# GNN layer on one core: the last end three slots sooner, and one-hots summed by three halvings

### What does this kernel compute?

```python
ones = jnp.ones(src.shape[0], dtype=feat.dtype)
out_deg = jnp.maximum(jax.ops.segment_sum(ones, src, num_segments=n), 1.0)
in_cnt = jax.ops.segment_sum(ones, dst, num_segments=n)
t1 = feat @ W1
msg = t1[src] + feat[src] * feat[dst] @ W2
scale = jnp.sqrt(out_deg[src]) * jnp.sqrt(out_deg[dst])
msg = msg / scale[:, None]
agg = jax.ops.segment_sum(msg, dst, num_segments=n)
embed = jnp.where(in_cnt[:, None] > 0, t1 + agg, jnp.zeros_like(t1))
embed = embed + b
embed = jax.nn.leaky_relu(embed, negative_slope=0.01)
norm = jnp.linalg.norm(embed, axis=1, keepdims=True)
embed = embed / jnp.maximum(norm, 1e-12)
...
x = _layernorm(x + embed, axis=-1)
```

### What was edited?

Two edits, and one that makes room. The last end stands three slots sooner (496 becomes 493), so each of its steps moves ahead three slots. The reduction over eight tiles becomes three additions of halves, 8 tiles to 4, to 2, to 1, each waiting for the one ahead. The tile `iota_h` of 128 x 128 f16 lives only in the first stage now, and `hot_half` is new.

```diff
+LAST_SOONER = 3
...
-        iota_h = sb("iota_h", [P, P], F16)
...
+            iota_h = sb1("iota_h", [P, P], F16)
...
+            hot_half = sb2("hot_half", [P, TILES // 2, W], BF16)
...
+            ends[-1] = (ends[-1][0] - LAST_SOONER,) + ends[-1][1:]
             end_at = {at: n for n, (at, _, _) in enumerate(ends)}
...
                         dve.wait_ge(s_hot, g + 1)
 
-                        with nc.allow_low_precision("whole numbers up to 8"):
-                            nc.vector.tensor_reduce(hot_sum[:, g % 2, :], hot[:, g % 2, :, :].rearrange("p t w -> p w t"),
-                                                    AX_X, ALU.add).then_inc(s_hotsum, 1)
+                        nc.vector.tensor_tensor(hot_half[:, :, :], hot[:, g % 2, 0:TILES // 2, :],
+                                                hot[:, g % 2, TILES // 2:TILES, :], ALU.add).then_inc(s_half2, 1)
+                        dve.wait_ge(s_half2, g + 1)
+                        nc.vector.tensor_tensor(hot_half[:, 0:TILES // 4, :], hot_half[:, 0:TILES // 4, :],
+                                                hot_half[:, TILES // 4:TILES // 2, :], ALU.add).then_inc(s_fourth, 1)
+                        dve.wait_ge(s_fourth, g + 1)
+                        nc.vector.tensor_tensor(hot_sum[:, g % 2, :], hot_half[:, 0, :], hot_half[:, 1, :],
+                                                ALU.add).then_inc(s_hotsum, 1)
```

More of the change, by code:

```diff
@@ L629, in build @@
             s_rows = [sem(f"s_rows{q}") for q in range(RING)]
-            s_hot = sem("s_hot"); s_hotsum = sem("s_hotsum")
+            s_hot = sem("s_hot"); s_hotsum = sem("s_hotsum"); s_half2 = sem("s_half2"); s_fourth = sem("s_fourth")
             s_grp = sem("s_grp")
```

### What does the profiler show before the change?

How to read it: one execution, slowest core, us unless ns; L and a number is a source line. 1 busy time by engine, 2 the same in 40 slices (tenths; PEclk the granted TensorE clock), 3 DMA queues, 4 the chain that set the end, 5 groups by cost and what they waited for, 6 DMA issues and landing times.

```text
span 1065.4 us, 30232 instructions
## 1 busy us (share of the span) xinstructions
PE 899.2 (84%) x12472; PEld 796.6 (75%) x12472; DVE 775.8 (73%) x1586; ACT 480.2 (45%) x1221; POOL 695.9 (65%) x678
## 2 busy tenths in 40 slices
PE   3356650289999999999999999999999999999993
PEld 2245550178888888888898888888888888888882
DVE  8998979846667777767776786686776767776742
ACT  5689997423334334334333333333433433433421
POOL 3738960377777777777777777777777777777000
PEclk9995555589999999999999999999999999999997
DMA  9200004755556666665666665666666665655000
GB/s 318 67 1 2 2 1 156 254 157 159 169 169 177 176 171 172 173 176 169 177 176 168 177 178 167 178 177 171 176 171 170 172 178 168 180 159 170 23 23 18
DMA packets 68114, 155.75 MB, mean 146 GB/s; under 512 B 12006, under 2 KB 37668, under 8 KB 67972
## 3 DMA queue, kind: packets, MB, share of 16 engines
q0 software_dynamic: 40144, 123.12, 40.9%
q1 hardware_dynamic: 27828, 30.65, 8.9%
HBM read 137.69 MB, written 16.03 MB: 144 GB/s over the span
## 4 chain that ended last, share of the span: by engine, by line
PE 63%; DVE 12%; ACT 10%; POOL 7%; issue 5%; DVEq 1%; DMA 1%; POOLq 0%
PE g_ps L873 36%; PE grp_ps L836 8%; PE emb_ps L912 8%; PE win_ps L854 7%; POOL y_rows L735 7%; ACT yp L479 5%; ACT lo_hotp L473 4%; PE uvT_ps L900 2%; DVE xs L446 2%; DVE yp L432 1%; DVE lo_hot L989 1%; DVE hot_sum L950 1%; PE grp_ps L842 1%; DVE lo_hot L365 1%; DVE yp L328 1%
## 5 line engine op out<-in xcount | busy, mean ns | idle before, releaser
L735 POOL DMA_INDIRECT y_rows<-y_parts,idx_tab x616 | 587.1, 953 | 193.7 <-issue 183.1
L873 PE MATMUL g_ps<-yp,counts 128*128 128x256 bf16 (+1 forms) x4410 | 567.0, 273 | 0.0
L873 PEld LDWEIGHTS g_ps<-yp,counts 128*128 128x128 f16 x4410 | 406.8, 98 | 47.8
L768 ACT CAST counts<-win_ps 128x392 f16<-128x392 f32 x480 | 230.7, 484 | 443.8 <-PE win_ps L854 429.4
L989 DVE TENSOR_TENSOR key_hot<-iota_w,pairs 128x1568 f16<-128x1568 f16 x120 | 116.6, 971 | 175.6 <-PE win_ps L854 171.5
L854 PE MATMUL win_ps<-key_hot,lo_hot 128*128 128x98 f16 x1920 | 167.4, 210 | 48.4 <-DVE lo_hot L989 47.2
L854 PEld LDWEIGHTS win_ps<-key_hot,lo_hot 128*128 128x128 f16 x1920 | 129.6, 99 | 68.5 <-DVE lo_hot L989 48.2
L989 DVE TENSOR_TENSOR lo_hot<-iota_w,pairs 128x2048 f16<-128x2048 f16 x120 | 146.9, 1225 | 43.2 <-PE win_ps L854 42.7
L836 PEld LDWEIGHTS grp_ps<-hot,y_rows 128*128 128x128 bf16 x3696 | 103.5, 96 | 21.8 <-issue 12.4
L836 PE MATMUL grp_ps<-hot,y_rows 128*128 128x48 bf16 x3696 | 106.5, 183 | 14.3 <-DVE cnt L969 8.4
L297 POOL TENSOR_TENSOR lo_hotp<-iota_half,lo 128x2048 bf16<-128x2048 bf16 x24 | 87.8, 3691 | 26.4 <-PE step_ps L544 26.2
(11 more groups left out here) (134 smaller groups left out, 692.3 us busy)
## 6 DMA issues: line engine op xcount, KB each, us to landing
y_rows<-y_parts,idx_tab POOLq DMA_INDIRECT x616
y_parts<-yp SPq DMA_DIRECT2D x6, 1344.0 KB, 5.1
xs<-in_x_dram SPq DMA_DIRECT2D x1, 6144.0 KB
xb<-in_x_dram SPq DMA_DIRECT2D x48, 128.0 KB
out_dram<-o_sb SPq DMA_DIRECT2D x48, 128.0 KB
src_i<-in_src_t_dram SPq DMA_DIRECT2D x1, 784.0 KB, 4.7
y_parts<-yp SPq DMA_DIRECT2D x1, 768.0 KB, 4.4
y_parts<-yp SPq DMA_DIRECT2D x1, 576.0 KB, 5.6
```

The lines of the kernel that those rows point to most:

```text
L735: nc.gpsimd.indirect_dma_start(out=y_rows[:, g % RING, t, :], out_offset=None, in_=y_dram[:, :], in_offset=bass.IndirectOffsetOnAxis(ap=id ...
L768: nc.scalar.copy(counts[:, c % 2, :, i * WN:(i + 1) * WN], win_ps[:, i % 2, 0:KEYS].rearrange("p (d s) -> p s d", s=BLOCKS)).then_inc(s_cn ...
L873: last = nc.tensor.matmul(g_ps[:, c % 2, 0:n], counts[:, c % 2, s, :], yp_1[:, s, m * D:m * D + n], start=(s == 0 and m == PARTS - 1), sto ...
```

### How long did it take before?

| | us |
|---|---|
| median of 3 runs (lowest, highest) | 1066.87 (1066.28, 1067.74) |
| the profiled execution: its own time | 1067.32 |
| its span, first to last instruction | 1065.4 |
| TensorE matmuls busy | 899.2 (84%) |
| VectorE busy | 775.8 (73%) |
| ScalarE busy | 480.2 (45%) |
| GpSimd busy | 695.9 (65%) |

### Faster or slower?

Change in run time: -0.51%.

The changed kernel takes **1061.73 us** in the median of five runs (1060.48 to 1062.36), beside 1067.2 us (1066.28 to 1067.74) for the kernel before: ratio 0.9949, 95% interval 0.9938 to 0.996. The forecast was 1062.5 us, and faster.

A forecast was written before the change was run, and what follows sets the result against it. From 308 us to the last product TensorE sets the pace, losing time to VectorE; GpSimd's gathers pace up to group 9. From 1067.32: - 3.0 (halvings) + 0.5 (gathers) - 2.3 (last end) = 1062.5 us, range 1060.5 to 1065.5.

The forecast's parts named there:

- The path through `hot_sum`: At eight short TensorE waits for `cnt`, halvings save 0.38 us each, 3.0 us; the other 69 groups gain nothing.
- The gathers' term: Up to group 9, gathers meeting a halving lose 0.05 us a group: 0.5 us added, between nothing and 2.5.
- The long waits: The other eight TensorE waits for `cnt`, 0.87 us at 356.16, have no `hot_sum` ahead, so they stay.
- The last end: Behind the last product, end 48's weights start 1.44 us sooner; with the clock 1.44 or 3.17, taken as 2.3.
- I take 1042.25: Time at which `sums` of end 48 can start, its last `xb` bytes falling before 1042.25.
- `degrees` later than 1042.7 on the old time scale: Sign in the last end that the forecast is wrong: `degrees` of end 48 starting after that time.
- The clock: At end 48's weights, TensorE staying at the high level gains another 1.73 us; undecided, so the middle was taken.
- Rival 1: At the eight places TensorE finds another input just as late, so halvings bring nothing: 1065.5 us; chance 0.10.
- Rival 5: Both edits, halvings and the earlier last end, miss: 1067 us; chance 0.04.
- Rival 2: The last end gains nothing, through `xb` seen late or end 47's later `embed`: 1064.8 us; chance 0.07.
- Rival 3: A halving that comes during a gather waits for its end; 21 us at the eight places, 1086 us; chance 0.04.
- Rival 4: Every group up to 9 meets a gather at its worst, + 2.5 in place of + 0.5: 1064.5 us; chance 0.03.

The follow-up runs named there:

- the move alone: Kernel before with only the last end three slots sooner, the reduction of `hot_sum` kept: 1065.8 us, ratio 0.9986.
- copy first: Changed kernel with the copy of end 48's `uvT` put ahead of end 47's `row_norm` on ScalarE: 1059.87 us.
- extra halvings: Changed kernel with the first halving made eight more times in each of groups 0 to 9: 1062.21 us.
- its own `xb`: Changed kernel with the last `xb` in a place of its own (room of `idx_tab`) and loaded one end earlier: 1059.57 us.
- with both: Changed kernel with the last `xb` in its own place, loaded earlier, and the `uvT` copy ahead of end 47's `row_norm`: 1058.72 us.

### Why was the prediction right, point by point?

- **The path through `hot_sum`: right, and shown.** The saving at a place was taken as 0.38 us and is 0.37; eight places by 0.38 gave 3.0, and eight halved groups alone bring 3.5, of which some 0.5 are shorter long waits (their eight waits sum to 4.6 us, 5.09 before). The halvings take 262, 208 and 187 ns for a forecast 249, 199 and 174: the estimated 0.52 ns an element holds ((262 - 187) / 144 = 0.52), the fixed part is 162 and not 149 ns. The row of 1100 ns for the reduction was worth trusting. The table in the Trainium skill, "VectorE: DVE Perf Modes", perf-mode tier table, gives an estimate by which this edit loses 1.0 us; the trace's 1100 ns and the run with the halvings alone (3.7 us faster) disagree with it here.
- **The gathers' term was mis-sized.** Forecast + 0.5 us (between 0 and 2.5); group 9 starts 0.14 us sooner, not 0.5 later, and eight times the halvings add no more than 0.06 us to the 82 gathers. The wrong step is "loses about half a halving, 0.1 us". In its own row the VectorE instruction had 0.31 us left when the gather began, and the gather lost 0.19: the first 0.13 us are free. By that, an estimate, a halving of 0.26 us costs a gather that begins somewhere under it 0.03 us on average. In the changed kernel 5 of 616 gathers that began under a halving took 0.98 to 1.03 us, none of them in groups 0 to 9. The rule of the Trainium skill, "SBUF — State Buffer", "Who interferes with whom", is an exclusive lock. The trace agrees for a gather behind a VectorE instruction, which waits for its end. It does not agree for a halving that meets a gather: that one is held by 0.07 us at most.
- **The long waits: missing from the sum.** The forecast let them stay at their length. They shrank from 5.09 to 4.31 us over eight, as idle stretches of VectorE fell elsewhere; why they fall where they do is open.
- **The last end: right in its steps, smaller in size.** The start of the weights was to be 1.44 us sooner and is 0.99. The forecast put `xb` at 1042.25, 1.46 us behind the weights of end 47; it was seen as landed 2.11 us behind them (2.10 with the move alone). 0.25 us of this is that the last bytes fall up to 1.71 us behind them (1038.75) in place of 1.46; the rest is that `degrees` starts 0.40 us behind the last bytes (1038.75 to 1039.15), which the forecast counted at nothing. Then the copy and the weights follow as forecast, 3.40 us behind `degrees` (3.60 in the forecast). The step that failed is "I take 1042.25". The forecast had named `degrees` later than 1042.7 on the old time scale as a sign that it is wrong. That sign came: the weights of end 47 start 3.75 us sooner now, so 1039.15 is 1042.90 on the old scale. The landing is not the same each time either: with the copy first it is seen 1.78 us behind the weights.
- **The clock: both answers occur.** The forecast took the middle. In the change's profiled execution the clock fell to 0.50 (1.2 GHz) for the weights of end 48, and these 1.73 us were not gained; with the move alone it stayed at 1.00 (2.4 GHz) with the same idle stretches, 1.27 and 1.56 us:

```profile
1043.68 0.16 DVE L1015 COPY degrees<-g_ps 128x1 f32<-128x1 f32 x1 [5.18 <-DMA xb<-in_x_dram]
1044.74 0.66 PE L904 MATMUL uvT_ps<-ident,uv 128*128 128x128 f32 x4 [1.27 <-DVE uv L1020]
1047.08 1.99 PE L916 MATMUL emb_ps<-w_sb,uvT 128*128 128x256 f32 x8 [1.56 <-ACT uvT L790]
1049.11 0.48 DVE L1045 SCALAR_TENSOR_TENSOR emb<-emb_ps,has,bias_sb 128x256 f32<-128x256 f32 x1 [0.72 <-PE emb_ps L916]
```

- **The rest of the last end held.** `embed` to `o_sb` of end 48 took 4.02 us (forecast 4.03), with the `layer_norm` of end 47 inside it and no wait for its store.
- **The rivals.** Rival 1 (the wait changes owner) falls with the waits: they are gone, and so is their time. Rival 5 (both edits miss) falls with the two runs of one half each. Rival 2 (the last end gains nothing) falls with the move alone, whose interval is below 1. Rival 3 (halvings wait for gathers) falls with the extra halvings: held by 0.07 us, not by 0.95. Rival 4 (gathers at worst, 0.25 us a group) falls with them too. The forecast put rival 2 (1064.8, 2.5 us below 1067.3) among the times that can't be told from no change, though its own limit was 2.1 us, and its range has + 0.9 us at the upper end that it does not work out.

In the sum: - 3.0 + 0.5 - 2.3 = - 4.8 was forecast; - 3.0 - 0.7 (long waits) - 1.1 (last end), with group 9's - 0.1 counted beside them, was measured in the profile. The forecast came near by luck in part: two misses, the gathers' (0.6) and the long waits' (0.7), went one way and the last end's (1.2) the other.

### What carries over to other kernels?

Before an instruction is made shorter, find the waits that it stands ahead of, and count those alone: here eight of 77 places carried nearly the whole gain, and the wait of 0.40 us ahead of them told its size (0.37 us) well. A time taken from one row, as that of one long gather, is to be tried on the others before it is multiplied: thirty more rows of the same trace gave the rule. Where ends follow each other over four engines, write down for each engine what it has ahead of the last end's steps, and when the last load lands; moving the copy ahead of a norm, and giving the last load a place of its own, brought more (3.0 us) than moving the end by three slots (1.25 us).

### What did the hardware show unasked?

- A VectorE `tensor_reduce` over the last, strided axis took 1100 ns for eight tiles (384 elements) and 481 ns for four (192): over twice as long for twice the elements. Three `tensor_tensor` took 262, 208 and 187 ns for 192, 96 and 48 results.
- The transfer of the last `xb`, 106 rows, moved at 45 to 49 GB/s with a DMA share of 0.13 to 0.14, that of about two of the 16 engines, and lasted from about 1036.5 to 1038.75 us; its reader started 0.4 us behind its last bytes.
- A gather that began while VectorE was in an instruction with two SBUF inputs, or in an f32 copy within SBUF, ended 0.81 or 0.82 us behind that instruction's end, wherever that instruction had begun over 0.1 us ahead and ran on for more than 0.16 (25 of 25 in the kernel before); alone it takes 0.95 us.
- Weights of end 48 ran at either level of the clock behind the same idle stretches (1.3 and 1.6 us), and at the higher in all three kernels in which TensorE stood less in all (0.96 and 0.56 with the copy first, 0 and 1.73 with its own `xb`, 0 and 0.57 us with both). With 1.95 and 0.56 us (one slot sooner) it was the lower (3.46 us). The five runs of the change spread over 1.9 us, and those of copy first over 0.7, which would fit a level that changes from one execution to the next; this wasn't shown.
